# The distance between GpSimd's inflows and VectorE's scans in a state space loop

## What was changed

An inflow from step 4 on waited until the scan four steps back had ended, which is when its buffer is free. It now waits for the scan two steps back. The four buffers stay.

```diff
-    DECAYS, INFLOWS, PRODUCTS = 2, 4, 3
+    DECAYS, INFLOWS, PRODUCTS, AHEAD = 2, 4, 3, 2
...
             if step >= INFLOWS:
 
-                pool.wait_ge(scanned.sem, scanned.at(step + 1 - INFLOWS + DECAYS))
+                pool.wait_ge(scanned.sem, scanned.at(step + 1 - AHEAD + DECAYS))
             nc.gpsimd.tensor_tensor(inflow[:, step % INFLOWS], du[:, c], Bs[:, n], ALU.mult)\
               .then_inc(inflow_ready.sem, 1)
```

## The computation

```python
deltaA = jnp.exp(jnp.einsum('bld,dn->bldn', delta, A))
deltaBu = jnp.einsum('bld,bln,bld->bldn', delta, B, u)
...
def step(h, inputs):
    dA_t, dBu_t, C_t = inputs
    h = h * dA_t + dBu_t
    y = jnp.einsum('bdn,bn->bd', h, C_t)
    return (h, y)
...
y = y * jax.nn.silu(res)
out = y @ W_out + x
```

## The kernel as it stood

| | before |
|---|---|
| median of 3 runs | 1789.92 us (1787.05 to 1790.18) |
| the profiled execution's own time | 1795.41 us |
| its span | 1793.6 us |
| VectorE busy | 1231.6 us (69%) |
| GpSimd busy | 707.0 us (39%) |
| inflows, L2287, 128 of them | min 1257, median 1632, max 1767 ns |
| scans, L2211, 128 of them | min 1209, median 1215, max 1225 ns |
| products, L2250, 128 of them | min 658, median 667, max 1744 ns |
| VectorE's wait for the tanh, L2256 | 19.1 us, 15 times, longest 3.9 us |

### Its profile

The page is one execution under the profiler, slowest core; times in us unless marked ns, Lnnn a source line. Parts: engine busy times, 40 slices in busy tenths (PEclk is TensorE's granted clock), DMA queues, the critical chain, the costliest instruction groups (busy, mean ns, idle before and its releaser), DMA issues. The chain is left out here.

```text
span 1793.6 us, 26035 instructions
## 1 busy us (share of the span) xinstructions
PE 1570.2 (88%) x8448; PEld 1223.3 (68%) x8448; DVE 1231.6 (69%) x2572; ACT 930.8 (52%) x1983; POOL 707.0 (39%) x632
## 2 busy tenths in 40 slices
PE   6998868979999888788877887889999897999899
PEld 4777668967777888344433454667888786888787
DVE  5888747657777678789979986445666534666643
ACT  5555445756665555564446433225555444556543
POOL 5999833323222233176718665102221231222222
PEclk9999979989999999989999998999999899999999
DMA  3221131111112211000000000001111121111211
GB/s 122 74 82 50 36 115 63 60 51 33 47 47 77 80 68 54 27 1 1 1 27 1 1 1 6 7 17 53 47 39 70 36 70 57 48 33 46 71 53 47
DMA packets 29564, 81.46 MB, mean 45 GB/s; under 512 B 6037, under 2 KB 10905, under 8 KB 27305
## 3 DMA queue, kind: packets, MB, share of 16 engines
q1 hardware_dynamic: 28296, 74.05, 12.7%
q0 software_dynamic: 1184, 6.37, 1.0%
HBM read 79.36 MB, written 1.05 MB: 45 GB/s over the span
## 5 line engine op out<-in xcount | busy, mean ns | idle before, releaser
L880 POOL TENSOR_TENSOR head_low<-head,head_high 128x512 fp32r<-128x512 f32 x64 | 81.8, 1279 | 459.2 <-ACT head_high L870 458.5
L2287 POOL TENSOR_TENSOR rings<-du,Bs 128x512 f32<-128x512 f32 x128 | 196.7, 1547 | 162.6 <-DVE du L2193 79.1
L1779 POOL TENSOR_TENSOR experts_low<-experts,experts_high 128x1536 fp32r<-128x1536 f32 (+1 forms) x64 | 144.7, 2264 | 285.3 <-ACT experts_high L1725 163.3
L1232 ACT ACTIVATE probs<-banks,neg_max 128x512 f32<-128x512 f32 (+3 forms) x256 | 132.1, 529 | 150.8 <-DVE neg_max L1142 150.8
L2026 PE MATMUL banks<-rings,ident 128*128 128x512 f32 x256 | 138.8, 637 | 49.4 <-DVE rings L2250 49.4
L2211 DVE TENSOR_TENSOR_SCAN state<-banks,rings 128x512 f32<-128x512 f32 x128 | 155.5, 1215 | 1.1 <-ACT banks L2114 1.0
L218 PE MATMUL banks<-experts_high,xnT_high 128*128 128x384 f32 (+1 forms) x384 | 139.7, 364 | 6.1 <-POOL experts_low L1779 6.1
L1476 DVE SCALAR_TENSOR_TENSOR hidden<-banks,weight,act_out 128x96 f32<-128x96 f32 (+1 forms) x192 | 62.7, 369 | 115.5 <-ACT act_out L1444 115.0
L1444 ACT ACTIVATE act_out<-banks 128x256 f32<-128x256 f32 (+2 forms) x112 | 47.6, 425 | 174.1 <-PE banks L218 173.9
L218 PE MATMUL banks<-experts_low,xnT_high 128*128 128x384 f32 (+1 forms) x384 | 137.6, 358 | 0.0
L218 PE MATMUL banks<-experts_high,xnT_low 128*128 128x384 f32 (+1 forms) x384 | 137.5, 358 | 0.0
(11 more groups left out here) (287 smaller groups left out, 4768.9 us busy)
## 6 DMA issues: line engine op xcount, KB each, us to landing
head<-in_heads SPq DMA_DIRECT2D x64, 384.0 KB, 3.0
experts<-in_experts SPq DMA_DIRECT2D x16, 1152.0 KB, 5.3
experts<-in_experts SPq DMA_DIRECT2D x16, 768.0 KB, 4.2
values<-in_values SPq DMA_DIRECT2D x32, 256.0 KB, 3.2
coef<-in_spline_coef POOLq DMA_DIRECT2D x8, 768.0 KB, 4.6
idx<-in_lut_idx SPq DMA_DIRECT2D x16, 134.0 KB, 2.2
x<-in_x SPq DMA_DIRECT2D x2, 512.0 KB, 4.5
w_in<-in_w_in SPq DMA_DIRECT2D x1, 1024.0 KB, 5.0
```

The costliest lines, as they stand in the source:

```text
L1232: last = nc.scalar.activation(prob_tile(i), score_tile(i), ACT.Exp, bias=neg_max[:, i:i + 1], scale=QK_SCALE, accum_out=row_sum[:, i:i + 1])
L1779: nc.gpsimd.tensor_tensor(parts[gpar][1][:, columns], raw[gpar][:, columns], parts[gpar][0][:, columns].bitcast(FP32), ALU.subtract)\
L2287: nc.gpsimd.tensor_tensor(inflow[:, step % INFLOWS], du[:, c], Bs[:, n], ALU.mult)\
```

## Forecast, written ahead of the run

VectorE was taken to set the pace inside the state space loop. From 1789.9 us, 13 us of product time gained and 7 us of lost slack gave 1784 us, with 1776 to 1792 in 8 of 10 cases.

## Timing with the edit

Run time stayed within half a per cent, down by 0.31%.

The changed kernel takes 1786.24 us (median of 14 runs, 1781.39 to 1791.13) against 1791.18 us for the kernel before in the same comparisons (14 runs, 1787.05 to 1794.87). The ratio is 0.9969, with a 95% interval of 0.9958 to 0.9980: 3.6 to 7.5 us faster, 5.6 us in the middle. The profiled execution took 1784.44 us, its span 1782.6 us.

The account below looks back on a forecast made before the run.

Parts of the forecast that it names:

- 162.6 us of idle time: GpSimd in the state space loop, one inflow per step: 162.6 us to spare.
- 13 of the 16.2 us: VectorE's 128 products took 102.0 us instead of 85.8; 13 of the 16.2 us lost were expected back.
- the product of 1.70 us: Product beside the inflow begun at 809.28, 0.11 us ahead of it: said to last until about when the inflow had ended.
- the Bs row alone: Release of inflows: with the new distance nearly all follow a scan's end, later than the Bs row, so the product goes first.
- The cost: Slack lost between GpSimd and VectorE: about 6 us at extra operations and 1 us at the normalisation's addition, 7 in all.
- the eight delta and du operations: GpSimd's extra operations of about 1.7 us: each makes the next inflow some 1.0 us late, about 6 us.
- the normalisation's addition: An addition in the normalisation, where the tighter coupling was to cost 1 us.
- The other side: GpSimd falls out of step for several steps, few collisions go, ten waits over 1.5 us: about 1797 us; slower 0.15.

## Looking back

### Why the prediction was right

**The main cause.** Sixteen products of the first 32 steps of the two passes no longer stand behind an operation of GpSimd, in all but two of them an inflow: product time between 750 and 1100 us fell from 102.0 to 89.3 us, by 12.7 us, of which 12.4 us in the first 32 steps of the passes. A product that begins while an inflow runs is slow (1.70 us); one that begins first is not (0.67 us), and the inflow waits instead (1.64 in place of 1.26 us), which costs little, as GpSimd still waits 73.0 us for the ends of scans there. (I had counted all its 162.6 us of idle time before the change as spare; 79.1 of them are waits for the first du of a pass.) Before, the store of a Bs row released GpSimd 20 times; with the change never. That the inflow does it was shown in the kernel before by cutting every inflow from step 4 on to 16 of its 512 points: in the first 32 steps the slow products away from the uncut delta and du operations went and the kernel took 1772.92 us, ratio 0.9902 (0.9874 to 0.9930). That the moment of the release counts was shown by releasing the inflow with the end of the product, near the same distance: 71 of the 128 products took at least 0.16 us more than the median of 0.667.

The Trainium skill says of this (SBUF — State Buffer, section SBUF: two separate sides) that VectorE and GpSimd share a pair of SBUF ports as an exclusive lock, taken by whichever starts first for its whole instruction, and that on VectorE's side it bears on operations with two SBUF inputs. The traces agree: the product and `u<-u,silu_z` (1224 ns beside inflows, 693 without) are slowed, while an operation with one input in PSUM keeps its time (736 and 734 ns).

**The gain, step by step.** I forecast that 13 of the 16.2 us by which the products ran over would come back; 12.7 did. Why they were slow and why the new wait puts the product first was right too. One reading was loose: the product of 1.70 us did not end about when the inflow had ended. It ended at 811.09 us; the inflow began at 809.28, and undisturbed ones take 1.26 us, so that by this estimate it ended near 810.5 and the product then did its own 0.6 us of work. Where I was too narrow is the cause of the release. I wrote of the Bs row alone, and before the change that holds for 14 of the 16 slow products. But with only the inflows that wait for a Bs row held back, 8.3 of the 12.4 us came, and 4.4 us of excess stayed or arose beside inflows that GpSimd ran ahead of VectorE, one behind another, while VectorE was held up. And a wait for the scan three back, which I took to be as good before that kernel was run, left half of the excess: there the Bs row still came last 12 times.

**The cost.** I forecast 7 us: 6 because the eight delta and du operations would make the next inflow up to 1.0 us late each, and 1 for the normalisation's addition. This term was too large, and it is the step that missed. VectorE waited for an inflow just twice, once a pass. The timeline of the kernel after:

```profile
780.76 1.75 POOL L2300 TENSOR_TENSOR du<-delta,u 128x512 f32<-128x512 f32 x1
...
782.48 4.72 POOL L2287 TENSOR_TENSOR rings<-du,Bs 128x512 f32<-128x512 f32 x3
...
784.26 1.22 DVE L2211 TENSOR_TENSOR_SCAN state<-banks,rings 128x512 f32<-128x512 f32 x1 [1.16 <-POOL rings L2287]
```

The du operation puts the next inflow one place back on GpSimd, and scan 15 begins 1.16 us late, as sized; but at the other three such places of a pass VectorE has a gating operation or stands waiting for a tanh or a decay anyway, and the delay is hidden. The normalisation's addition added nothing to speak of: the product beside it was 1.48 us over, where two were 1.44 us over in sum before.

In the second pass the sum comes out. The first 32 steps have 5.84 us less of product excess, 1.16 us more of waiting for an inflow, 0.38 more for a decay and 0.68 more for a tanh, which VectorE reaches earlier than it is ready: -5.84 + 2.22 = -3.62 us, and the steps are 3.64 us shorter. So the first 32 steps cost about 2.2 us a pass, 4.4 in all, of which 2.3 us are for inflows.

The last 32 steps, of which I had expected only the addition's 1 us, were 2.5 us longer in the first pass and 1.4 us shorter in the second, by the two profiled executions. Nearly all of that is waiting for the tanh (1.7 us more, 1.35 us less). The other 0.8 us of the first pass is a small operation of the normalisation on VectorE, of 128x8 points and with inputs only in SBUF, that now began beside an inflow and took 1.00 us:

```profile
849.75 3.35 POOL L2287 TENSOR_TENSOR rings<-du,Bs 128x512 f32<-128x512 f32 x2 [0.16 <-DVE state L2211]
852.12 1.00 DVE L226 TENSOR_TENSOR rs<-rs 128x8 f32<-128x8 f32 x1
```

Before, at 860.50 us and with no inflow running, it took 0.17 us; in the second pass it took 1.0 us in both kernels.

**The total.** The sum was 13 gained less 7 lost, 6 us faster, and 5.6 us was measured (3.6 to 7.5). That it came so near is in part luck: the cost in the first 32 steps was 4.4 us where I had 6 and 1, about 2.6 us too large. With the measured terms the sum is 12.4 less 4.4 = 8.0 us, above the interval; less the 1.2 us that the last 32 steps of both passes came out longer it is 6.8, inside it. But those 1.2 us are mostly tanh waits, read from one execution of each kernel, and what they are in the median isn't shown. The two profiled executions differ by more, 1795.41 less 1784.44 = 11.0 us, and part of that is chance: in the first pass of the one before VectorE once waited 3.92 us for a tanh, where the second pass had 1.01.

TensorE's rows in that stretch of the kernel before (stretch, length, busy, matmuls, mean granted clock; first and second pass):

```profile
770.00:790.00 20.00, 14.99 (x41) 0.83 0.00 1
950.00:970.00 20.00, 15.20 (x47) 1.00 0.00 0
```

The mean granted clock was 0.83, a mix of 1.2 and 2.4 GHz, against 1.00, 2.4 GHz throughout, in the second pass; in the 20 us before, TensorE had been busy for 12.5 us at a mean of 0.74. The tanh needs the gate and up matmuls, and in the 20 us up to the end of each of the nine waits of 2.5 us or more in the loops of these seven traces the mean granted clock was 0.74 to 0.91. Short waits follow such stretches too: in the kernel after, the clock was 0.74 between 750 and 770 us and the wait that ended at 770.04 lasted 1.35 us. That the clock makes them was not tested by itself.

**The other side.** I gave the main way to lose as GpSimd taking several steps to fall in again after each extra operation, with ten new waits of over 1.5 us. It didn't come: two waits of 1.16 us, and in the first 32 steps not one product over 0.69 us. GpSimd did need time to fall in again, as the three inflows without a pause behind the du operation show (782.48 us, above), but the products of these steps took 0.67 us each. What puts it back into step was not tested by itself.

### What to carry to other kernels

When an operation's mean stands well above its median, list its slow ones and look at what the other engines began just before each; which event released that work matters more than how much of it there is. If two engines exclude each other, release the one with time to spare by an event that falls just after the critical one has begun its operation, and let it run only little ahead, so that it can't go on and start at a random moment. Closing one of the two ways into a collision can open the other, so look at the trace again. Price the waits that a tighter coupling adds only where the critical engine has no other delay in that step: of eight places here two counted.

### What was unexpected

- The rule "released by a scan's end, the product goes first" fails where VectorE has another operation between the scan and the product. At steps 32 and 33 it first takes y from PSUM (`u<-u,vec,banks`, not slowed). In the kernel after:

```profile
822.15 1.22 DVE L2211 TENSOR_TENSOR_SCAN state<-banks,rings 128x512 f32<-128x512 f32 x1
...
823.28 0.72 DVE L2217 SCALAR_TENSOR_TENSOR u<-u,vec,banks 128x512 f32<-128x512 f32 x1
823.92 1.34 DVE L2250 TENSOR_TENSOR rings<-state,Cs 128x512 f32<-128x512 f32 x1
```

  The product is 0.67 us over, in both steps and both passes, with and without the change; with inflows of 16 points these four are gone. Some 2.7 us lie there; taking them was not tried.
- With the inflow released by the end of the product, 71 products took at least 0.16 us over the median, 11.5 us more in all than with the change; the kernel's median was only 2.8 us higher, as the tanh waits shrank by 6.7 us at the same time. A busy time that is won or lost on the critical engine isn't the kernel's time while that engine still waits for others in the same loop.
